# Latent attention: two token loads moved to the head of SyncE's list, the reciprocal of the softmax sums moved within VectorE's unit

## The edit

- `load_next(0, 0)` and `load_next(0, 1)`, which load the first two 128-token tiles of batch 1 into `x_raw`, become the first two instructions of SyncE in this stage. Before, they stood in the passes p = 0 and p = 1 of batch 0.
- SyncE's waits for the stores of the split rows and columns stand ahead of `load_keys(1)` in the last pass of batch 0. Before, they stood ahead of batch 0 as a whole.
- `invert(n, j)`, the reciprocal of unit j's sums, stands in unit j behind its `pT_lo` and ahead of its other VectorE work. Before, it was the first of VectorE in unit j + 1.

```diff
@@ SyncE, head of the stage
+            for t in range(2):
+                load_next(0, t)
             sp.sem_inc(kvT_loaded, 16)
...
             sp.wait_ge(kr_stored, 16)
-            sp.wait_ge(rows_stored, 16 * (B - 1))
-            sp.wait_ge(cols_stored, 16 * (B - 1))
 
             def batch(b, first=False, last=False):
...
                         sp.wait_ge(k_mm, HP * (b + 1))
+                        if first:
+                            sp.wait_ge(rows_stored, 16 * (B - 1))
+                            sp.wait_ge(cols_stored, 16 * (B - 1))
                         load_keys(b + 1)
...
-                    if not last and p % 4 < 2:
+                    if not last and p % 4 < 2 and not (first and p < 2):
                         load_next(b, p // 4 * 2 + p % 4)
...
@@ VectorE
             def unit(n, j):
                 u = UNITS * n + j
-                if (at := lagged(n, j, 1)) is not None:
-                    invert(n, at)
                 k, i = ahead(n, j)
...
                                       pT[:, slot, 0, :, cols].bitcast(F32), ALU.subtract).then_inc(pT_lo, 1)
+                if j < UNITS:
+                    invert(n, j)
                 if j % 4 == 2 and (at := lagged(n, j, PV_LAG + 4)) is not None:
```

## The computation

```python
q_hk = (hidden_q @ Wq.T).reshape(b, s, H, K)
q_big = jnp.einsum('bshk,hkq->bshq', q_hk, w_kc_q)
...
q_r = jnp.einsum('bshq,hqr->bhsr', q_big, W_qr)
k_r = jnp.einsum('bld,hdr->bhlr', kv_rope, W_kr)
scores = jnp.einsum('bhsr,bhlr->bhsl', q_r, k_r)
attn = jax.nn.softmax(scores, axis=-1)
ctx_c = jnp.einsum('bhsl,bld->bhsd', attn, kv_rope)
ctx_lat = jnp.einsum('bhsd,hkd->bshk', ctx_c, w_kc_kv)
out = ctx_lat.reshape(b, s, H * K) @ Wo.T
```

## Baseline

| | us |
|---|---|
| median of 3 runs | 1283.93 (1283.38 to 1284.89) |
| the profiled execution's own time | 1285.35 |
| its span | 1283.5 |
| TensorE busy in the span | 1114.3 (87%) |
| VectorE busy | 957.5 (75%) |
| ScalarE busy | 714.3 (56%) |
| GpSimd busy | 446.7 (35%) |

### One profiled run, no edit

One profiled execution on the slowest core, in us unless ns is written; L12 is line 12 of the kernel. 1 busy time (PEld: TensorE's weight loads), 2 busy tenths in 40 slices (PEclk: granted clock), 3 DMA queues, 4 the chain that ended last, 5 costly groups with the idle time before them and its releaser, 6 DMA issues. The chain is left out here.

```text
span 1283.5 us, 18708 instructions
## 1 busy us (share of the span) xinstructions
PE 1114.3 (87%) x5605; PEld 834.7 (65%) x5605; DVE 957.5 (75%) x1869; ACT 714.3 (56%) x1435; POOL 446.7 (35%) x418
## 2 busy tenths in 40 slices
PE   5556779888645899999999999999999999959998
PEld 1244544444234678878788878878788787647887
DVE  5889869999464777777777777777777777448885
ACT  4888876767433665555556556565655556311221
POOL 3541104566552433433433334343333334100000
PEclk9967779999666999999999999999999999979999
DMA  8546772100137353655655655636636543060001
GB/s 292 162 161 217 264 272 75 54 18 29 57 91 236 100 168 79 205 193 142 198 170 160 175 180 163 174 121 185 220 100 191 148 140 99 9 240 17 33 33 50
DMA packets 82994, 180.42 MB, mean 141 GB/s; under 512 B 10077, under 2 KB 33143, under 8 KB 82551
## 3 DMA queue, kind: packets, MB, share of 16 engines
q1 hardware_dynamic: 81175, 173.93, 43.2%
q0 software_dynamic: 1760, 5.77, 1.6%
HBM read 109.40 MB, written 35.66 MB: 113 GB/s over the span
## 5 line engine op out<-in xcount | busy, mean ns | idle before, releaser
L1290 POOL TENSOR_TENSOR l_prob<-l_prob,l_rinv 128x512 f32<-128x512 f32 x256 | 266.4, 1040 | 455.7 <-DVE l_rinv L1533 455.7
L1462 ACT ACTIVATE l_pT<-l_psp 128x512 fp32r<-128x512 f32 x256 | 153.5, 600 | 216.6 <-PE l_psp L1353 215.5
L1366 PE MATMUL l_psc<-l_pT,l_kv 128*128 128x512 f32 x768 | 241.0, 422 | 0.0
L1467 ACT ACTIVATE l_prob<-l_pss,l_nmax 128x512 f32<-128x512 f32 x256 | 175.9, 687 | 83.7 <-DVE l_nmax L1542 80.7
L1542 DVE TENSOR_REDUCE l_nmax<-l_pss 128x1 f32<-128x512 f32 x256 | 174.8, 683 | 55.9 <-PE l_pss L1346 54.0
L1546 DVE TENSOR_TENSOR l_pT<-l_psp,l_pT 128x512 fp32r<-128x512 f32 x256 | 176.4, 689 | 46.7 <-ACT l_pT L1462 44.9
L1380 PE MATMUL l_pso<-l_outw,l_cT 128*128 128x512 f32 x768 | 208.0, 394 | 3.1 <-DVE l_acc L1559 3.1
L1353 PE MATMUL l_psp<-ident,l_prob 128*128 128x128 f32 x1024 | 157.9, 277 | 22.9 <-POOL l_prob L1290 21.1
L1353 PEld LDWEIGHTS l_psp<-ident,l_prob 128*128 128x128 f32 x1024 | 123.2, 141 | 74.2 <-POOL l_prob L1290 46.7
L1380 PEld LDWEIGHTS l_pso<-l_outw,l_cT 128*128 128x128 f32 x768 | 143.1, 188 | 39.4 <-DVE l_acc L1559 4.8
L1346 PE MATMUL l_pss<-l_kst,l_qst 128*128 128x512 f32 x512 | 161.6, 397 | 2.6 <-ACT l_prob L1467 2.6
(11 more groups left out here) (217 smaller groups left out, 1833.4 us busy)
## 6 DMA issues: line engine op xcount, KB each, us to landing
l_kst<-l_kpair SPq DMA_DIRECT2D x128, 256.0 KB, 4.4
l_outw<-s_b SPq DMA_DIRECT2D x64, 512.0 KB, 6.5
l_aw<-s_a SPq DMA_DIRECT2D x32, 512.0 KB, 3.3
s_b<-w_bparts SPq DMA_DIRECT2D x16, 512.0 KB, 4.2
s_xT<-l_xTnext SPq DMA_DIRECT2D x12, 512.0 KB, 5.2
l_xT<-s_xT SPq DMA_DIRECT2D x12, 512.0 KB, 5.0
w_outweights<-in_head_weights SPq DMA_DIRECT2D x16, 320.0 KB, 4.8
w_midweights<-in_head_weights SPq DMA_DIRECT2D x16, 288.0 KB, 4.6
```

Source lines behind the costliest of these rows:

```text
L1290: pool.tensor_tensor(prob[:, j % 4, :], prob[:, j % 4, :], rinv[:, j % 4:j % 4 + 1].broadcast_to([P, S]), ALU.mult).then_inc(normed, 1)
L1366: ins = pe.matmul(ps_c[:, slot, :], kv[:, x, c, :], pT[:, slot, y, c, :], start=(c == 0 and m == 0), stop=(c == TPB - 1 and m == 2))
L1462: act.activation(pT[:, (at // 4) % 2, 0, :, (at % 4) * P:(at % 4 + 1) * P], ps_p[:, at % 2, :].rearrange("p (c n) -> p c n", n=P), ACT.Cop ...
L1467: act.activation(prob[:, j % 4, :], ps_s[:, j % 2, :], ACT.Exp, bias=nmax[:, j % 4:j % 4 + 1], accum_out=rsum[:, j % 4:j % 4 + 1]).then_in ...
```

## Measured

| | before | after |
|---|---|---|
| median, us | 1283.66 (4 runs, 1282.52 to 1284.89) | 1269.27 (4 runs, 1267.83 to 1272.07) |
| profiled execution's own time, us | 1285.35 | 1269.21 |
| its span, us | 1283.5 | 1267.4 |
| TensorE busy, us | 1114.3 | 1108.8 |
| VectorE busy, us | 957.5 | 978.0 |

A forecast was written before the change was run, and what follows sets the result against it. TensorE was taken to bound the kernel from about 416 us to the end of the units. 10.7 + 3.5 = 14.2 us; 1283.9 - 14.2 = 1269.7 us, 8 times in 10 between 1263.5 and 1275.

The forecast's parts named there:

- The term of 10.7 us: Start of the units: VectorE's 10.89 us stall in unit 1 and TensorE's 10.68 us idle time go; 10.7 us gained.
- the chain that the forecast told: Unit 1: SyncE issues the token load behind its store waits; the reciprocal stands behind the token's statistics, so everything stops.
- no wait of equal size would follow: Start of the units: nothing as large replaces the removed wait, as the next pair's weights and keys are issued earlier too.
- The clock: Start of the units: granted clock is low and TensorE needs steady work before it rises; no gain or loss counted.
- 3.5 us of the 9.6 us: TensorE's waits for the probabilities, 7.1 us steady and 2.50 us in the ramp: the moved reciprocal gives back 3.5 us.
- costs no work: VectorE in the units: moving the reciprocal ahead of longer pieces adds no work.
- can afford: VectorE in the units: it may wait a few tenths of a us for the exponential, which it can afford.
- The way to the slower side: VectorE's exponential wait delays most of 256 units by 0.1 us; some 25 us lost, near 1298 us; chance slower 0.04.

## Looking back

### Why the prediction was right

**The main cause is the first token load.** The forecast was that VectorE's stall in unit 1, 10.89 us of waiting for a tile whose load SyncE issued only behind its waits for the stores, would go, and with it 10.68 us in which TensorE was idle. It did. With the two loads alone at the head of SyncE's list, and nothing else changed, the kernel took 1271.7 us against 1284.1 us: 12.4 of the 14.4 us of the whole change, with a ratio of 0.9906 (0.9891 to 0.992). In its trace the stretch from the first scores to the first transposes of normed tokens is 20.1 us long, in the kernel before 31.1 us: 11.0 us. The term of 10.7 us was 1.7 us too small by the medians, 0.3 us by that stretch of the traces; the measured interval, some 10 to 14 us, contains it.

Two links of the chain that the forecast told were not quite so. It named the waits for the stores as what made the load late. With these waits moved away alone, and the load left in its place behind the stores, the stall was 11.93 us and the kernel took 1282.0 us against 1284.1 us: what counts is that the load goes ahead of the stores, not only of the waits. It also named the reciprocal, which stood behind the token's statistics, as what stopped the chain. With the reciprocal moved ahead of them alone, TensorE still stood 9.03 us, since the next unit's row maximum stands behind the statistics too.

**Nothing took its place.** The forecast held that no wait of equal size would follow. In the changed kernel TensorE's largest single wait from 387 to 1076 us, so from the place where it stood 10.68 us before, is 1.4 us. The reason it gave, that the next weights and keys are issued earlier too, was not needed: with the waits for the stores left in their old place the time was the same, 1271.7 against 1271.9 us.

**The clock was left out of the sum, and its share is small.** Granted clock and busy time from 386 to 400 us, the kernel before and then the kernel after; the columns are stretch, length, busy us with the number of instructions for TensorE's matmuls and weight loads, VectorE, ScalarE and GpSimd, the granted clock, the share of DMA time and GB/s:

```profile
386.00:400.00 14.00, 3.71 (x10) 2.21 (x9) 1.92 (x6) 1.69 (x4) 0.36 (x2) 0.50 0.86 284
```

```profile
386.00:400.00 14.00, 11.58 (x47) 8.83 (x45) 9.39 (x20) 7.02 (x16) 5.94 (x6) 0.75 1.03 301
```

Before, the granted clock was 0.50 here, the lower level of 1.2 GHz, while TensorE had been idle for most of the stretch, and the nine query matmuls behind the stall took 4.15 us. With no stall they took 2.84 us, and 3.13 us with the early loads alone: the granted clock was 0.50 from 388 to 389 us and 1.00 from 390 us on. That is 1.0 to 1.3 us more than the idle time that went; the first products with the values gave some of it back, 1.65 us at the lower clock after the change against 0.98 us before it. The Trainium skill, in "TensorE: Matmul & The Clock Gate", Part 1, says that the gate passes fewer pulses after a time of little activity. The trace agrees in part, with 0.50 granted all through the idle time and for the first matmuls behind it. But the idle time did not bring the clock down: 0.50 was granted from 386 us on already, while TensorE still worked.

**The moved reciprocal came out near in size, but its sum was not the one forecast.** The forecast took 3.5 us of the 9.6 us for which TensorE waited for the normalised probabilities. With the reciprocal moved alone the kernel took 1281.1 us, 3.0 us less, ratio 0.9979 (0.997 to 0.9988). Those waits went, but TensorE now stands 5.1 us in 15 waits for the accumulator and 3.7 us in 3 waits for the low parts, which the forecast did not have.

The forecast said that the move "costs no work". VectorE was busy for 957.5 us before and for 977.7 us with the reciprocal moved alone, although the reciprocals' own durations add up to nearly the same, 40.3 us and 41.9 us: instructions overlap less. In 64 units VectorE now also takes the reciprocal ahead of the accumulator's addition. The same unit, timelines of all engines, first the kernel before:

```profile
592.45 0.69 DVE L1546 TENSOR_TENSOR l_pT<-l_psp,l_pT 128x512 fp32r<-128x512 f32 x1 [0.37 <-ACT l_pT L1462]
593.06 0.68 DVE L1559 TENSOR_TENSOR l_acc<-l_pso,l_acc 128x512 f32<-128x512 f32 x1
...
593.97 1.19 PE L1380 MATMUL l_pso<-l_outw,l_cT 128*128 128x512 f32 x4
594.25 0.15 DVE L1533 RECIPROCAL l_rinv<-l_rsum 128x1 f32<-128x1 f32 x1
594.32 0.67 DVE L1542 TENSOR_REDUCE l_nmax<-l_pss 128x1 f32<-128x512 f32 x1
```

Then the kernel after:

```profile
575.43 0.69 DVE L1547 TENSOR_TENSOR l_pT<-l_psp,l_pT 128x512 fp32r<-128x512 f32 x1 [0.37 <-ACT l_pT L1465]
...
576.10 0.16 DVE L1536 RECIPROCAL l_rinv<-l_rsum 128x1 f32<-128x1 f32 x1
...
576.35 0.69 DVE L1562 TENSOR_TENSOR l_acc<-l_pso,l_acc 128x512 f32<-128x512 f32 x1
...
577.27 0.96 PE L1383 MATMUL l_pso<-l_outw,l_cT 128*128 128x512 f32 x3 [0.21 <-DVE l_acc L1562]
```

Before, the addition starts 0.61 us behind the start of the low part, and TensorE does not wait for it. After, it starts 0.92 us behind it, with the reciprocal between them, and TensorE stands 0.21 us. The instruction that follows the reciprocal starts 0.07 us behind it in its old place and 0.25 us in its new one. The forecast had such delays of VectorE as something it "can afford"; in these units it could not.

Where the gain lies is seen when TensorE's transposes of normed tokens, twelve sets in all, are taken as landmarks; sets 1, 4 and 12 come at about units 7, 47 and 175. The columns are differences of their start times, us; the last one ends at the start of the last output matmul:

| kernel | units 7 to 47 | units 47 to 175 | unit 175 to the end |
|---|---|---|---|
| before | 110.5 | 358.5 | 247.2 |
| reciprocal moved alone | 107.9 | 360.3 | 245.9 |
| early loads and late waits, reciprocal not moved | 109.6 | 358.4 | 247.0 |
| whole change | 107.4 | 360.4 | 246.3 |

6.0 of the 7.1 us of waits for the probabilities lay in the first of these parts, and there the move gains 2.6 us. In the 128 units behind it only 0.7 us of such waits were left to gain; 4.2 us of waits for the accumulator came, and the kernel is 1.8 us slower there, or 2.0 us by the other pair of rows. So the moved reciprocal costs time in the steady middle and gains at its two ends. Nor do the waits alone account for the gain: from set 1 to the end TensorE is idle for 13.1 us before and 13.1 us with the reciprocal moved alone, while its busy time fell from 703.1 to 701.0 us. In which matmuls that lies, and why, is not shown.

So 3.5 us forecast against 3.0 us measured is a near hit by luck in part: a difference of which only one side was forecast. The same holds for the whole sum, 14.2 us against 14.4 us. Measured apart, the two parts give 12.4 and 3.0 us, one term having been too small by 1.7 us and the other too large by 0.5 us; the 15.4 us that these make also show that 0.2 us is finer than these medians resolve.

On top of the early loads the reciprocal brought 2.6 us by the medians (1271.9 to 1269.3 us, of two sessions), but the ratios to the kernel before are 0.9897 and 0.989 with intervals that overlap, so this is not settled apart from zero. The two parts alone multiply to 0.9906 x 0.9979 = 0.9885, beside the 0.989 of the whole: within the intervals they add up.

**The way to the slower side did not come.** It was that VectorE's wait for the exponential of its own unit would cost 0.1 us in most of the 256 units. VectorE does wait longer there, 17.0 us in 70 times against 12.5 us in 52 times before over 677 us, so by 4.5 us and not by some 25 us, and TensorE's time for the same work fell from 716.2 to 714.0 us. The 1.8 us lost in the middle go this rival's way, at a small fraction of its size; the waits that came there are for the accumulator.

### What to carry to other kernels

A long idle time at the start of a stage is worth a look at when the transfer it ends on was issued, and at what the issuing engine was waiting for just before: here 12 us came from two lines that put a load with no inputs in the stage ahead of all waits. Taking the wait away in front of the issue was not enough, since the load then ran behind the stores. In a steady stretch bound by another engine, a small instruction moved forward in an engine's list takes waits from its readers and gives some to the readers of what it overtook; count both, and for each stretch apart: here the move gained 2.6 us in some 40 units at the start and lost 1.8 us in the 128 units behind them.

### What the runs showed of the hardware that was not expected

A 256 KB load issued behind stores that are under way did not land earlier for being issued earlier. In the kernel before it was issued when the last store had landed, and its reader started 5.2 us behind the issue. With the waits for the stores moved away and the load left in its place it was issued 2.6 us earlier, counted from the first unit, with the last two of seven stores under way and two weight loads issued just ahead of it (these stood ahead of it before, too), and its reader started 8.8 us behind the issue, 1.0 us later than before. Counted from the issue of the last store, the load is issued 3.5 us earlier and read at the same time, after 12.9 us against 12.8 us. The Trainium skill, in "DMA: Bandwidth & Descriptors", section "Queues, rings and completion order", says that on each DMA engine the descriptors of a ring are consumed in ring order. The trace fits that, in that the earlier issue bought no earlier landing, but does not prove it: the engines were busy all the time from the issue to the landing (DMA share 0.90 or more in each us), and transfers that share them without an order could land as late.

SyncE's issue itself took longer while stores were under way: 0.33 us for the weight load `l_aw` behind landed stores and 1.18 us behind stores under way, 0.43 us and 1.73 us for the token load.

The granted clock in the same instructions differs between traces of programs that are equal up to there: the twelve query matmuls of the prologue took 4.42 us in the kernel before (granted 0.65) and 3.01 us in the one with late waits alone (granted 1.00). The time ahead of the first unit spread from 376.7 to 382.4 us over six traces. The clock explains this only in part: with the reciprocal moved alone and with loads and late waits the twelve matmuls took 4.41 and 4.43 us, and the time ahead of the first unit was 379.7 and 382.4 us. Spans of single traces should be compared from a landmark of the changed stage on.
